# Stacked attention operands in 7 transfers a quad: parts kept in DRAM with the heads inside

### What does this kernel compute?

```python
q, k, v = heads(x @ Wq + bq), heads(x @ Wk + bk), heads(x @ Wv + bv)       # 16 heads of 16
att = jnp.where(causal, einsum('bhqd,bhkd->bhqk', q, k) / 4, -inf)
y = einsum('bhqk,bhkd->bhqd', softmax(att), v)
qc, kc, vc = heads(x @ Wcq + bcq), heads(ctx @ Wck + bck), heads(ctx @ Wcv + bcv)   # ctx: 1601 rows
y = y + einsum('bhqk,bhkd->bhqd', softmax(einsum('bhqd,bhkd->bhqk', qc, kc) / 4), vc)
x = x + tanh(g_xattn) * (y @ Wp + bp)
# then x + tanh(g_ffn) * (routed experts + shared expert)(layernorm(x))
```

### What does the change do?

The DRAM tensor of the parts gets the shape [half, piece, 6, 16, 8, 1090] instead of [half, piece, 3, 128, 1090]: the row inside a head comes before the head. The queries' parts are written six times (each of QP's entries has its own copy), with the order of the products changed so that queries need one transfer of 96 partitions and keys three (48, 32 and 16 partitions). A piece is written by 6 (queries) or 3 transfers instead of one. The counts on the semaphores follow.

```diff
-    QP, KP = (0, 0, 1, 1, 0, 2), (0, 1, 0, 1, 2, 0)
+    QP, KP = (0, 0, 0, 1, 1, 2), (0, 1, 2, 0, 1, 0)
...
-        wrote = [event(f"wrote{i}", 16, P=3, F=3, M=3) for i in range(2)]
+        wrote = [event(f"wrote{i}", 48, P=4, F=4, M=4) for i in range(2)]
...
-        stacked = [event(f"stacked{g}", 12 * 16, **loads[g]) for g in range(4)]
-        stacked_rest = [event(f"stacked_rest{g}", 6 * 16, **loads[g]) for g in range(4)]
+        stacked = [event(f"stacked{g}", 4 * 16, **loads[g]) for g in range(4)]
+        stacked_rest = [event(f"stacked_rest{g}", 3 * 16, **loads[g]) for g in range(4)]
...
-                    act.wait_ge(wrote[piece % 2], part, piece // 2)
+                    act.wait_ge(wrote[piece % 2], part, (0, 0, 2, 1, 3, 3)[piece])
...
-                        for r, src in enumerate(KP if dst is kst else QP):
-                            eng.dma_start(dst[g][D * r:D * r + D, :, c0:c0 + cn],
-                                          scr["parts"][ch, PIECES.index(kind), src][64 * v:64 * v + 64, 0:cn].rearrange(
-                                              "(h d) c -> d h c", d=D)).then_inc(done[g].sem, 16)
+                        rows_of = scr["parts"][ch, PIECES.index(kind), :, :, 4 * v:4 * v + 4, 0:cn]
+                        for r0, nr in ((0, 6),) if dst is qst else ((0, 3), (3, 2), (5, 1)):
+                            eng.dma_start(dst[g][D * r0:D * (r0 + nr), :, c0:c0 + cn],
+                                          rows_of[0:nr].rearrange("r d h c -> (r d) h c")).then_inc(done[g].sem, 16)
...
-                    eng.dma_start(scr["parts"][ch, PIECES.index(kind)][:, :, 0:cn].rearrange("k p c -> p k c"),
-                                  split[piece % 2][:, :].rearrange("p (k c) -> p k c", k=3)[:, :, 0:cn]
-                                  ).then_inc(wrote[piece % 2].sem, 16)
+                    piece_of = split[piece % 2][:, :].rearrange("p (k c) -> p k c", k=3)
+                    for r, src in enumerate(QP if kind == "q" else range(3)):
+                        eng.dma_start(scr["parts"][ch, PIECES.index(kind), r, :, :, 0:cn].rearrange("d h c -> h d c"),
+                                      piece_of[:, src, 0:cn]).then_inc(wrote[piece % 2].sem, 16)
...
-        "parts": dram("parts", [2, 3, 3, 128, 1090], BF16),
+        "parts": dram("parts", [2, 3, 6, 16, 8, 1090], BF16),
```

More of the change, by code:

```diff
@@ L777, in item @@
                     for i in range(2):
-                        dve.wait_ge(wrote[i], part, (2 - i) if part.more else 0)
+                        dve.wait_ge(wrote[i], part, (3, 1)[i] if part.more else 0)
                     if part.kind == "X":
@@ L1093, in item @@
                     for i in range(2):
-                        sp.wait_ge(wrote[i], part, 2 - i if ch == 0 else 0)
+                        sp.wait_ge(wrote[i], part, (3, 1)[i] if ch == 0 else 0)
                     for kind, dst, c0, cn, done in (("q", qst, 0, 2 * T, stacked), ("ck0", kst, 0, 2 * T, stacked),
                                                     ("ck3", kst, 2 * T, T + TC - 2 * T, stacked_rest)):
-                        for r, src in enumerate(KP if dst is kst else QP):
-                            eng.dma_start(dst[g][D * r:D * r + D, :, c0:c0 + cn],
-                                          scr["parts"][ch, PIECES.index(kind), src][64 * v:64 * v + 64, 0:cn].rearrange(
-                                              "(h d) c -> d h c", d=D)).then_inc(done[g].sem, 16)
+                        rows_of = scr["parts"][ch, PIECES.index(kind), :, :, 4 * v:4 * v + 4, 0:cn]
+                        for r0, nr in ((0, 6),) if dst is qst else ((0, 3), (3, 2), (5, 1)):
+                            eng.dma_start(dst[g][D * r0:D * (r0 + nr), :, c0:c0 + cn],
+                                          rows_of[0:nr].rearrange("r d h c -> (r d) h c")).then_inc(done[g].sem, 16)
                 elif what == "xr":
@@ L1113, in item @@
                     for i in range(2):
-                        sp.wait_ge(wrote[i], part, (2 - i) if part.more else 0)
+                        sp.wait_ge(wrote[i], part, (3, 1)[i] if part.more else 0)
                     full(sp, part, ("shared", NQ - 1))
```

### Where does the old version spend its time?

The page is one execution under the profiler, slowest core; times in us unless marked ns, Lnnn a source line. Parts: engine busy times, 40 slices in busy tenths (PEclk is TensorE's granted clock), DMA queues, the critical chain, the costliest instruction groups (busy, mean ns, idle before and its releaser), DMA issues. The chain is left out here.

```text
span 5628.8 us, 95250 instructions
## 1 busy us (share of the span) xinstructions
PE 4517.3 (80%) x25568; PEld 2004.0 (36%) x25568; DVE 3610.4 (64%) x7745; ACT 2670.0 (47%) x5363; POOL 1530.2 (27%) x2169
## 2 busy tenths in 40 slices
PE   4998989898888888888888889898989963999400
PEld 2333333333333333333333333333333322888300
DVE  4776767676767676767676767675857632444344
ACT  0654545454545454545454545454545551555200
POOL 3122323131313232323232323232323131000376
PEclk7998999999999999999999999999999986999755
DMA  4534333333334342424242434343334325555454
GB/s 97 89 64 82 80 82 80 78 84 78 84 72 88 69 91 65 92 64 96 60 99 63 93 69 92 70 86 70 91 67 95 55 80 157 166 166 166 141 154 139
DMA packets 373013, 522.32 MB, mean 93 GB/s; under 512 B 62374, under 2 KB 235048, under 8 KB 372520
## 3 DMA queue, kind: packets, MB, share of 16 engines
q1 hardware_dynamic: 308712, 399.92, 32.5%
q0 software_dynamic: 43008, 103.87, 6.5%
q10 hardware_dynamic: 20800, 12.58, 0.8%
HBM read 326.63 MB, written 188.51 MB: 92 GB/s over the span
## 5 line engine op out<-in xcount | busy, mean ns | idle before, releaser
L612 ACT ACTIVATE prob<-scores 128x512 f32<-128x512 f32 (+3 forms) x4352 | 2143.8, 561 | 1834.4 <-PE scores L427 1829.9
L764 DVE TENSOR_REDUCE pmx<-ring 128x1 f32<-128x512 f32 (+1 forms) x3328 | 1991.7, 661 | 176.5 <-PE ring L505 168.2
L427 PE MATMUL scores<-stacks 98*128 98x512 bf16 (+3 forms) x4352 | 1320.0, 379 | 98.6 <-ACT prob L612 48.2
L505 PE MATMUL ring<-stacks 96*128 96x512 bf16 x3072 | 1003.9, 398 | 337.3 <-DVE rest L836 153.9
L449 PE MATMUL outs<-prob,vt 128*32 128x512 f32 x8704 | 1135.4, 595 | 2.1 <-POOL prob L947 1.8
L427 PEld LDWEIGHTS scores<-stacks 98*128 98x128 bf16 (+1 forms) x4352 | 346.8, 100 | 1340.6 <-ACT prob L612 696.1
L505 PEld LDWEIGHTS ring<-stacks 96*128 96x128 bf16 x3072 | 304.1, 100 | 766.3 <-DVE pmx L764 278.0
L764 DVE TENSOR_REDUCE mc<-ring 128x1 f32<-128x128 f32 (+3 forms) x1024 | 437.0, 483 | 200.0 <-PE ring L522 198.0
L836 DVE SCALAR_TENSOR_TENSOR rest<-ring,bcol,split 128x512 f32<-128x512 f32 (+1 forms) x224 | 153.1, 684 | 488.1 <-ACT split L645 300.3
L947 POOL TENSOR_SCALAR_AFFINE_SELECT prob<-prob 128x512 f32<-128x512 f32 x256 | 162.5, 635 | 943.7 <-ACT prob L612 942.1
L1003 POOL TENSOR_TENSOR split<-rest,split 128x512 bf16<-128x512 f32 (+1 forms) x224 | 217.2, 976 | 515.7 <-DVE split L839 515.2
(11 more groups left out here) (156 smaller groups left out, 4162.7 us busy)
## 6 DMA issues: line engine op xcount, KB each, us to landing
stacks<-scratch_parts SPq DMA_DIRECT2D x768, 128.0 KB, 5.9
stacks<-scratch_parts SPq DMA_DIRECT2D x384, 136.1 KB, 10.0
scratch_parts<-split SPq DMA_DIRECT2D x64, 768.0 KB, 3.9
e_xin<-scratch_slots SPq DMA_DIRECT2D x160, 256.0 KB, 2.8
scratch_outs<-e_yo SPq DMA_DIRECT2D x160, 256.0 KB, 2.2
den<-scratch_dn POOLq DMA_DIRECT2D x256, 128.0 KB, 2.9
scratch_parts<-split SPq DMA_DIRECT2D x32, 816.8 KB, 4.3
ct<-in_ctx_t_dram SPq DMA_DIRECT2D x16, 800.5 KB, 5.6
```

Source lines behind the costliest of these rows:

```text
L427: eng.matmul(ps[0:m, k, q0:T], kst[g][0:KR + 2, j, k0:k0 + m], qst[g][0:KR + 2, j, qc + q0:qc + T], start=True, stop=True).then_inc(scored ...
L505: eng.matmul(dst, qst[g][0:KR, j, 128 * qt:128 * qt + 128], kst[g][0:KR, j, T + 512 * of:T + 512 * of + 512], start=True, stop=True).then_ ...
L612: eng.activation(prob[0:m, n % 2, j, q0:T], ps[0:m, i % SB, q0:T], ACT.Exp, scale=SCALE).then_inc(exped.sem, 1)
L764: eng.tensor_reduce(dst, src, AX.X, ALU.max).then_inc(free_of(part, it), 1)
```

### How long did it take before?

| what | value |
|---|---|
| median of 3 runs | 5653.5 us (5652.23 to 5654.86) |
| profiled execution | 5630.64 us, its span 5628.8 us |
| TensorE matmul, VectorE, ScalarE, GpSimd busy | 80%, 64%, 47%, 27% of the span |
| moved by DMA | 522.32 MB, mean 93 GB/s |
| mean granted TensorE clock | 0.899 of full speed |

### What did the forecast say?

TensorE was taken to set the pace, 80% busy; no change in the loop, and in the prologue some 4 us gained against 3.9 us lost, a gain of 0 to 4 us: 5652 us expected, 5638 to 5664 eight times in ten.

### What happened to the run time?

Change in run time: +0.28%.

The kernel after took 5658.79 us (median of 35 runs), the kernel before 5645.48 us (35 runs). The ratio is 1.0028, 95% interval 1.002 to 1.0036: slower by about 16 us by the ratio (the medians are 13 us apart). The profiled execution of after took 5646.90 us, its span is 5645.1 us against 5628.8.

What follows compares the result with a forecast made beforehand.

Steps and rivals of the forecast that it cites:

- The rate of the write: Prologue: the doubled write of the queries, 768 KB more at the old rate, costs 3.9 us before the first load.
- The wide loads in the prologue: Prologue: the first quad's three wide transfers (1.5 MB) at the write's rate need about 8 us, gaining some 4 us.
- There it buys nothing: Steady loop: TensorE never waits for a stack, so cutting a quad's 18 issues to 7 gains nothing.
- The later write has several microseconds of slack: Loop: the later write has several microseconds of slack; the trace before shows ScalarE not held there by a write.
- The prediction's own way to slower: Loop: longer query write holds ScalarE; TensorE loses 1 us twice in each of 15 batches: 30 us, 5684 us; given little.

### Why was the prediction wrong?

The prediction said that in the loop over batches, where no wait for a stack was listed, the change buys nothing and costs nothing, and that gain and loss in the prologue leave 0 to 4 us of gain. Measured was a loss of 0.28%. The main cause: two effects of about 2% each, of which the prediction had priced neither, nearly cancel. The wide loads help and the half-width writes harm. With the loads put back to 18 narrow ones the changed kernel took 1.0235 of the time of before; with the writes at full width, all else as changed, 0.9795; as changed, 1.0028.

**The rate of the write: a mis-sized term.** The prediction charged the doubled queries' write 3.9 us more, at the old rate. ScalarE's wait for it grew from 3.9 to 11.8 us, by 7.9. The change turns the write's pattern so that the 8 heads come first, and such a transfer used half of the DMA engines' time: busy share 0.51 to 0.53 at 170 to 193 GB/s, where the old write shows 0.97 and 377 GB/s. With the same bytes written as 128 adjacent rows the share was 1.01, the rate 380 GB/s and the wait 5.7 us. The first load went out 11.1 us later than before (79.4 against 68.3), TensorE began on the first stack 8.3 us later (90.0 against 81.7), and of this the full-width writes took back all. The prediction also worked out 200 GB/s from 768 KB in 3.9 us, which is the whole time from issue to landing; the window inside the write shows 377.

**The wide loads in the prologue: right.** They were foreseen to run at about 200 GB/s, a gain of some 4 us. They ran at 195 (146 before), and the time from the first issue to TensorE's start fell from 13.4 to 10.6 us: 2.8 us. (The 1.5 MB go in four transfers, one for the queries and three for the keys, and not in three as the prediction has it.)

**"There it buys nothing" in the loop: the step that failed.** It rested on TensorE never waiting for a stack, which is true before and after. But the loads run on the same 16 DMA engines, busy to 98% meanwhile, as a 16 KB transfer of the softmax sums that goes through DRAM to VectorE. Behind a load of 18 narrow transfers (16 us at 141 GB/s) it landed after 8.5 us in the median, behind 7 wide ones after 4.6. VectorE stands still for the sums (150.1 us before and 76.7 after, between 400 and 4400 us), its value tiles come late, and TensorE meets it as a wait for VectorE: 61.7 us for value tiles before, 12.3 after. The test: in the kernel before, with its narrow loads, one of the four loads a batch was held until the sums were back. The transfer of the sums landed after 2.2 us in the median, VectorE's wait fell from 150.1 to 43.6 us and the time by 1.1%. So a wait that the list named after VectorE belonged to the loads. That is one load of four and about half of the 2%; the other half was not tested by itself.

**What a wait costs was not in the sum either.** The prediction compared lengths of waits. In the run with the held load TensorE's idle time fell by only 0.7 us a batch (36.9 to 36.2); the same 1438 matmuls took 246.5 us in place of 249.2, at a mean granted clock of 0.94 in place of 0.93. At the place of the held load the kernel before shows a stretch with TensorE busy for 1.51 of 4 us and then 10 us at a granted clock of 0.53, mostly the lower level of 1.2 GHz. With the load held, the 17 us from the sums' return on show TensorE busy for 16.55 us at the full clock:

```profile
2509.00:2526.00 17.00, 16.55 (x117) 6.98 (x117) 15.29 (x51) 10.83 (x21) 3.10 (x6) 1.00 0.88 127
```

The idle time that is won is partly lost again later: TensorE's wait for ScalarE's exponentials grew from 41.0 us before to 73.7 after, and ScalarE's wait for GpSimd's scatter to be done with the split buffer from 36.7 to 70.9, nearly the same with full-width writes (71.0). That the one wait causes the other was read from the lists and not tested.

**"The later write has several microseconds of slack": wrong, by another way than looked at.** The prediction's own way to slower, ScalarE held by the longer write (30 us), did not happen: between 400 and 4400 us the kernel after has no such wait. It was close, though. With the loads put back to narrow ones and the writes left as changed, ScalarE waited 58.4 us for a write there, in 13 batches. What did happen is that the same small transfers meet the longer write. In one batch of the kernel after, GpSimd waits for the inverse sums to reach DRAM while the queries' half-width write runs:

```profile
2640.43 2.07 POOL L971 DMA_DIRECT2D den<-scratch_dn  x4 [5.32 <-DMA scratch_dn<-dsum]
```

with the writes at full width the same line is

```profile
2560.28 1.99 POOL L971 DMA_DIRECT2D den<-scratch_dn  x4 [1.81 <-DMA scratch_dn<-dsum]
```

GpSimd is 3.5 us later, and so is the low part of the next split that it owes. VectorE in the kernel after then waits for GpSimd

```profile
2649.85 0.75 DVE L836 SCALAR_TENSOR_TENSOR rest<-ring,bcol,split 128x512 f32<-128x512 f32 x1 [4.47 <-POOL split L1003]
```

and TensorE, in the same batch and stretch (2606 to 2678 us), for VectorE:

```profile
PE ring L505 <- DVE rest L836: 3.3, 1, 3.3
```

a line that is missing in the same stretch with full-width writes. Before, this wait was 2.0 us there. In the mean over 14 batches this part of a batch (from the load of quad 1's stack to that of quad 2's) takes 69.6 us, and 64.3 with full-width writes. Of the 5.3 us, 2.0 are TensorE's idle time (9.2 against 7.2), and 3.3 are the same 323 matmuls taking longer (60.5 against 57.1 us, mean granted clock 0.90 against 0.95). That the turned, half-width write causes the loss is shown by the run; this path from GpSimd to TensorE is read from the timelines and was not tested by itself. A further 2.4 us a batch, in the half batch ahead of it, I have not traced.

**The range** of 5638 to 5664 us was made from the prologue alone, on a time before of 5653.5 us. That the median of 5658.79 us lies in it is luck: the kernel before took 5645.48 us beside it, and a slowdown of over 0.2%, which is what came, had been given a chance of 0.12. The loop's two terms, about 7.5 us a batch each way, were both missing from the sum. That the outcome was small was the meeting of two large terms, not the absence of any.

The Trainium skill bears on the loads as well: the page "SBUF — State Buffer", section "Door 1: The DMA port swizzle (why `[64,N]` ≈ `[32,N]`)", says that a transfer's bandwidth follows from how many of the 16 ports its partitions reach, and that 16 partitions reach 4. The direction agrees: 146 GB/s with 16 busy engines for transfers of 16 partitions, 195 for the wide ones. The runs changed the number and size of the transfers together with the partitions, so the ports as the reason are not shown.

### What carries over to other kernels?

Before turning a transfer's pattern, look at its first dimension and, after it, at the DMA share: a share of half with a queue full of work is the sign that a transfer does not spread over all engines. When loads and writes are changed together, time each alone, since a small sum can hide two large terms. And a bulk transfer that nobody waits for is not free: ask which small transfer stands behind it, and which engine waits for that one; holding one load back for some 13 us gave 1.1% here. Compare also the busy time of TensorE for the same matmuls, not only its waits: most of that 1.1% came as matmuls that ran at the full clock.

### What did the runs show of the hardware that was not expected?

- A write from 128 partitions whose first dimension is 8 shows a DMA share of 0.51 to 0.53 and 170 to 193 GB/s; with a first dimension of 128 and the same bytes, 1.01 and 380 GB/s.
- Loads of 16 partitions, 18 in a row, keep 16 DMA engines busy (share 1.05) at 146 GB/s; the same bytes in 7 transfers of 16 to 96 partitions run at 195.
- A 16 KB transfer issued behind such a load landed after 8.5 us in the median, and after 2.2 us when one of four loads was kept out of its way.
- TensorE, busy for 1.51 of 4 us, was then granted 0.53 of its clock for 10 us, and a group of eight matmuls took 1.94 us in place of 1.07. Over the loop the same 1438 matmuls a batch took from 246.5 to 251.7 us, by the kernel.
- SyncE ran so far ahead that moving a load by 8 of 136 places in its list, without a wait, left it in the same burst, 0.6 us behind the transfer it was put after.
